# Moving stages of the attention pipeline between and within its steps

**Profile.** The page is one execution under the profiler, slowest core; times in us unless marked ns, Lnnn a source line. Parts: engine busy times, 40 slices in busy tenths (PEclk is TensorE's granted clock), DMA queues, the critical chain, the costliest instruction groups (busy, mean ns, idle before and its releaser), DMA issues. The chain is left out here.

```text
span 1967.3 us, 34008 instructions
## 1 busy us (share of the span) xinstructions
PE 1597.0 (81%) x11108; PEld 1431.6 (73%) x11108; DVE 1272.0 (65%) x2850; ACT 864.9 (44%) x1508; POOL 562.7 (29%) x635
## 2 busy tenths in 40 slices
PE   2699999999999999999994767966868566637990
PEld 2588988988889889889883556856757456637990
DVE  4466667666676667665635778588695755555765
ACT  2255566555564555655543433433324212523550
POOL 5422123122231221321212212213212212673551
PEclk9699999999999999999996766768878768558995
DMA  5200001000010000000000000000000000544548
GB/s 135 77 1 0 0 12 44 1 0 0 11 44 1 0 0 1 1 1 0 0 1 22 0 1 1 1 0 1 1 0 2 1 1 15 182 138 125 160 141 277
DMA packets 54934, 68.97 MB, mean 35 GB/s; under 512 B 10240, under 2 KB 47872, under 8 KB 54816
## 3 DMA queue, kind: packets, MB, share of 16 engines
q1 hardware_dynamic: 45216, 43.25, 7.3%
q0 software_dynamic: 8448, 23.15, 3.9%
q10 hardware_dynamic: 1152, 1.06, 0.2%
HBM read 42.05 MB, written 25.38 MB: 34 GB/s over the span
## 5 line engine op out<-in xcount | busy, mean ns | idle before, releaser
L599 PEld LDWEIGHTS ACC<-w_w,g_w 128*128 128x128 f32 x3072 | 389.4, 188 | 44.7 <-DVE g_w L457 18.6
L599 PE MATMUL ACC<-w_w,g_w 128*128 128x256 f32 x3072 | 405.4, 282 | 14.5 <-DVE g_w L457 14.1
L585 PE MATMUL MID<-h,w_w 128*128 128x512 f32 x1536 | 405.5, 399 | 11.0 <-DVE h L386 11.0
L311 ACT ACTIVATE g_w<-MID,col 128x512 fp32r<-128x512 f32 x256 | 176.4, 689 | 385.8 <-PE MID L585 378.7
L457 DVE TENSOR_TENSOR g_w<-gfull,g_w 128x512 fp32r<-128x512 f32 x256 | 179.6, 702 | 239.2 <-ACT gfull L312 239.0
L585 PEld LDWEIGHTS MID<-h,w_w 128*128 128x128 f32 x1536 | 271.3, 189 | 59.6 <-DVE h L386 12.0
L192 POOL TENSOR_SCALAR veps<-mv 128x4 f32<-128x4 f32 x64 | 24.5, 382 | 662.6 <-DVE mv L374 662.6
L312 ACT ACTIVATE gfull<-MID,col 128x512 f32<-128x512 f32 x256 | 174.5, 682 | 0.0
L206 POOL TENSOR_TENSOR x<-x,b_bc (+2 forms) x128 | 132.5, 1064 | 55.1 <-DVE hn L380 55.1
L386 DVE TENSOR_TENSOR h<-full,h 128x512 fp32r<-128x512 f32 x128 | 101.3, 791 | 54.6 <-ACT full L262 51.7
L949 ACT ACTIVATE qkv_t<-cv 128x512 f32<-128x512 f32 x48 | 30.2, 630 | 220.0 <-DVE cv L1103 220.0
(11 more groups left out here) (241 smaller groups left out, 2890.6 us busy)
## 6 DMA issues: line engine op xcount, KB each, us to landing
xs<-slots SPq DMA_DIRECT2D x80, 129.0 KB
st_w<-w SPq DMA_DIRECT2D x8, 1024.0 KB, 7.4
ys<-slot_out SPq DMA_DIRECT2D x16, 512.0 KB, 6.5
gu_w<-wgu SPq DMA_DIRECT2D x16, 256.0 KB, 4.1
out<-x SPq DMA_DIRECT2D x8, 512.0 KB, 7.2
dn_w<-wd SPq DMA_DIRECT2D x16, 128.0 KB, 4.7
slot_out<-y,dest_i POOLq DMA_INDIRECT x80, 2.6
slots<-pad SPq DMA_DIRECT2D x9, 129.0 KB
```

Source lines behind the costliest of these rows:

```text
L311: act.activation(g_w[:, m, HI, :], MID[m][:], ACT.Gelu, bias=column(l, 8 + f)).then_inc(gelu_done, 1)
L585: last = pe.matmul(MID[m][:], w1_w[:, a, h, fs], h2[par][:, b, h, :], start=(i == 0), stop=(i == 5))
L599: last = pe.matmul(o, g_w[:, m, a, tok], w2_w[:, b, f, :], start=(f == 0 and i == 0 and t % 2 == 0), stop=(f == NF - 1 and i == 2), skip_g ...
```

**Timings so far.**

- time, median of 3: 1967.91 us (1967.0 to 1969.02)
- time of the profiled execution: 1969.02 us
- its span: 1967.3 us
- granted TensorE clock, mean: 0.867
- PE, DVE, ACT, POOL busy in the span: 1597.0, 1272.0, 864.9, 562.7 us
- PE, DVE, ACT, POOL busy from 1200 to 1250 us: 42.25, 35.53, 19.44, 9.14 us
- the same, 1300 to 1350 us: 29.90, 47.29, 14.83, 10.59 us
- the same, 1400 to 1450 us: 38.89, 42.26, 22.31, 8.34 us
- the same, 1450 to 1500 us: 31.96, 37.63, 13.92, 12.84 us

**Computes.**

```python
q = silu(causal_depthwise_conv(x @ Wq.T, conv_q))      # k and v likewise
beta = sigmoid(x @ Wb.T)
# delta rule, q and k scaled to length 1, v and k_beta scaled by beta
attn = -(k_beta @ k.T) * tri_strict                     # 32 x 32 in a chunk
for i in range(1, 32):                                  # inverse of a triangular system
    attn[i] += attn[i] @ attn
attn += eye
u, w = attn @ v, attn @ k_beta
for each chunk:                                         # state S, 64 x 64
    u_new = u - w @ S
    o = q @ S + (q @ k.T * mask_causal) @ u_new
    S = S + k.T @ u_new
o = mix * o + (1 - mix) * v                             # mix = sigmoid(x @ Wmix.T)
h = h + (o * rsqrt(mean(o * o) + EPS) * norm_w) @ Wo.T
```

**Patch.** Stages move in the loops of three engines; no instruction is added or removed. ScalarE: the normalised tokens (`normed`) go from the end of step -4 into step -3, and together with the high part (`tokens_high`) behind `gate_out`; the copies of the solution (`u_out`) go to the end of the step. VectorE: the tokens' low part (`tokens_low`) goes from step -3 to step -2; the low part of the output and the addition to `x` (`out_low`, `add_out`) come one step earlier, at a later place of the step. TensorE: the token transposes (`turn_tokens`) go behind the projection. The list of steps ends one step sooner.

```diff
--- before.py
+++ after.py
@@ -678,7 +678,7 @@
     NB = NG // 2
     ORDER = (2, 3, 0, 1, 4, 5)
     SPAN, HALF, LAG, RING = 12, 6, 18, 3
-    FIRST, LAST = -6, SPAN * (NB - 1) + LAG + 17
+    FIRST, LAST = -6, SPAN * (NB - 1) + LAG + 16
 
     def group_at(s, rel):
 
@@ -1011,9 +1011,6 @@
             act.wait_ge(S["table"], 1)
 
             for s in range(FIRST, LAST):
-                m = group_at(s, -3)
-                if m is not None:
-                    tokens_high(m)
                 for i in range(2):
                     m = group_at(s, 4 + i)
                     if m is not None:
@@ -1024,6 +1021,10 @@
                         gate_out(m, p)
                         if p < 4:
                             square(m, p)
+                m = group_at(s, -3)
+                if m is not None:
+                    normed(m)
+                    tokens_high(m)
                 for p in range(NCH):
                     m = group_at(s, p - 1)
                     if m is not None:
@@ -1031,10 +1032,6 @@
                 m = group_at(s, 0)
                 if m is not None:
                     gates(m)
-                for k in range(2 * NC):
-                    b = batch_at(s, LAG + k)
-                    if b is not None:
-                        u_out(2 * b + k // NC, k % NC)
                 m = group_at(s, 4)
                 if m is not None:
                     sums_out(m)
@@ -1045,9 +1042,6 @@
                 m = group_at(s, 6)
                 if m is not None:
                     diagonal(m)
-                m = group_at(s, -4)
-                if m is not None:
-                    normed(m)
                 for gi in range(2):
                     b = batch_at(s, LAG + 5 + 4 * gi)
                     if b is not None:
@@ -1056,6 +1050,10 @@
                         b = batch_at(s, LAG + 8 + 4 * gi + h)
                         if b is not None:
                             out_high(2 * b + gi, h)
+                for k in range(2 * NC):
+                    b = batch_at(s, LAG + k)
+                    if b is not None:
+                        u_out(2 * b + k // NC, k % NC)
 
 
         @block.vector
@@ -1268,18 +1266,9 @@
                     b = batch_at(s, LAG + 4 + 4 * gi)
                     if b is not None:
                         mixed(2 * b + gi)
-                m = group_at(s, -3)
+                m = group_at(s, -2)
                 if m is not None:
                     tokens_low(m)
-                for gi in range(2):
-                    for h in range(2):
-                        b = batch_at(s, LAG + 9 + 4 * gi + h)
-                        if b is not None:
-                            out_low(2 * b + gi, h)
-                    for j in range(2):
-                        b = batch_at(s, LAG + 11 + 4 * gi + j)
-                        if b is not None:
-                            add_out(2 * b + gi, j)
                 for i in range(2):
                     m = group_at(s, 4 + i)
                     if m is not None:
@@ -1306,6 +1295,15 @@
                 m = group_at(s, 6)
                 if m is not None:
                     v_scaled(m)
+                for gi in range(2):
+                    for h in range(2):
+                        b = batch_at(s, LAG + 8 + 4 * gi + h)
+                        if b is not None:
+                            out_low(2 * b + gi, h)
+                    for j in range(2):
+                        b = batch_at(s, LAG + 10 + 4 * gi + j)
+                        if b is not None:
+                            add_out(2 * b + gi, j)
                 b = batch_at(s, 12)
                 if b is not None:
                     system(b)
@@ -1487,9 +1485,6 @@
                     b = batch_at(s, LAG + k)
                     if b is not None and k % NC:
                         earlier(2 * b + k // NC, k % NC)
-                m = group_at(s, -3)
-                if m is not None:
-                    turn_tokens(m)
                 for i in range(2):
                     m = group_at(s, 4 + i)
                     if m is not None:
@@ -1498,6 +1493,9 @@
                     m = group_at(s, p - 1)
                     if m is not None:
                         projection(m, p)
+                m = group_at(s, -3)
+                if m is not None:
+                    turn_tokens(m)
                 for p in range(4):
                     m = group_at(s, p + 1)
                     if m is not None:
```

**Forecast.** The attention stage was taken as bound by VectorE in steps 0 to 5 and a TensorE, VectorE, ScalarE, TensorE chain in steps 6 to 11; 30 + 6 - 3, about 33 us more, gave 2001 us, range 1973 to 2033.

**Outcome.** The kernel now needs 4.1% more time.

| | before | changed |
|---|---|---|
| time, median | 1968.47 us (1967.0 to 1969.43) | 2048.89 us (2042.83 to 2054.7) |
| span of the profiled execution | 1967.3 us | 2041.0 us |
| granted TensorE clock, mean | 0.867 | 0.849 |
| ratio | | 1.0409, 95% interval 1.0372 to 1.0445 |

A forecast was written before the change was run, and what follows sets the result against it.

The forecast's parts named there:

- the first half: Attention stage, steps 0 to 5: new VectorE waits of about 9 us for each of three to four blocks, some 30 us.
- the copies of u: Steps 10 and 11: next products wait 2 to 3 us each, up to 18 us in four blocks, a third counted.
- 3 back: One step less at the end and fewer VectorE token waits in step 9 give back a few microseconds, summed as 3.
- step 2: VectorE, after its taps, must wait for ScalarE's silu, square, first tap and copy, about 2.6 us.
- the copies of the diagonal blocks: Moving these diagonal copies ahead of the copies of u gives back 1 us.
- steps 3 and 4: Step 3: normalisation and token copies with transposes join VectorE's chain, some 5 us; step 4: key-query products wait, about 2 us.
- steps 8 and 9: Second half of a block: no new wait priced for the addition to x; step 9 was credited with fewer token waits.
- a gain in step 9: Fewer VectorE waits for token parts there, with one step less at the end, give back a few microseconds.
- The other side of the forecast: Step 9: VectorE saves about 5 us, TensorE no longer stands for normalised tokens; then about 1955 us; faster 0.17.
- one step less at the end: End of the list of steps: together with fewer token waits in step 9, gives back a few microseconds.
- five of a block's twelve steps: New waits were priced in steps 2, 3, 4, 10 and 11 of the attention block.

**Why the prediction was right on the side and wrong on the size.**

**The main cause.** The change took the time from 1968.47 to 2048.89 us, about 80 us, because VectorE now stands in front of its own ready work for results that ScalarE and TensorE make in the same step. VectorE's waits in the attention stage grew from 133.3 to 206.8 us, and these 73.5 us are all of the difference between the two traces (73.7 us). The largest single share is that of the output's low part and the addition to `x`: they were put one step earlier and ahead of VectorE's long pieces. Left in that step but put behind the long pieces, with all else as changed, the kernel took 2008.09 us (2.35% over the kernel before, where the changed one is 4.09% over it); put back to the next step, 2003.07 us (1.97%). So taking these pieces out gives back 2.1 of the 4.1 points, and 1.7 of those come from their place in the step alone; moved alone they cost 1.56% (1993.63 us against 1964.88). The rest comes from the other two parts, which alone cost 1.08% (token pieces: 1986.27 us) and 1.10% (copies of u last in ScalarE's step: 1984.03 us).

**The step that failed: the half of a block in which the solution runs.** A block of attention work has twelve steps: in steps 0 to 5 VectorE inverts the triangular systems, in steps 6 to 11 the solution runs. The forecast was 30 us for the first half over all blocks, 6 for the copies of u and 3 back, so about 3 us for the second half and the end. In the traces the inversion halves lost 30.2 us, or 33.8 with the stretch ahead of the first landmark, and the solution halves 40.3 us. So nearly all that is missing was lost where the sum had 3 us. That the first half's total agrees is partly luck: 9 us a block were forecast, and the three blocks lost 12.3, 16.3 and 1.6 us.

**Right: the side, and what VectorE would do in the first half.** It was said that no arithmetic goes, and that VectorE, which hardly idles in the half of a block with the triangular systems, would wait there. VectorE's busy time stayed at 1272 us; in the third block's inversion half 60.12 us of work came to fill 80.32 us instead of 59.47 in 63.99.

**Right in size: step 2 and the copies of the diagonal blocks.** The wait for silu, square, first tap and copy was put at 2.6 us; the changed kernel shows 2.65 us there. Putting the diagonal copies ahead of the copies of u was to give back 1 us; the wait for them, 1.14 us in the kernel before, is gone.

**Short: steps 3 and 4.** The added wait in step 3 was put at about 5 us and the wait shows 7.39: besides ScalarE's pieces the chain holds eight transposes on TensorE (1.97 us) and the wait for the output's transposes behind them (1.28 us). In step 4 only the first key product was counted, 2 us; VectorE waited 2.64 us for it, 3.43 us for the second one, which TensorE does behind it in order, and 1.69 us for the output product, where the kernel before had waited 1.64 us for a key product.

**Wrong: steps 8 and 9 had no term for the addition to `x`.** The sum priced the output's low part in steps 2 and 3 and left out the addition, which comes one step earlier as well. It also took ScalarE's copy to be long there when the low part's turn comes, which holds in the inversion half shown but not everywhere: over the stage the kernel before already waited 25.3 us for that copy, in nine places. The old place let VectorE do the tower's norm and the statistics while TensorE made the product; in the new one VectorE waits first:

```profile
1400.49 1.30 DVE L1217 TENSOR_TENSOR r<-v,bk 32x512 f32<-32x512 f32 x2
...
1403.80 1.49 PE L1351 MATMUL bk<-ident,hn 128*128 128x128 f32 x8 [4.48 <-ACT hn L918]
...
1406.72 3.62 PE L1442 MATMUL bk<-r,tt 128*32 128x64 f32 x32
...
1410.27 2.08 PE L1473 MATMUL bk<-wo_w,ow 128*128 128x256 f32 x12
...
1412.39 0.69 DVE L1252 TENSOR_TENSOR x<-x,bk 128x512 f32<-128x512 f32 x1 [10.59 <-PE bk L1473]
1412.99 1.67 DVE L1083 SCALAR_TENSOR_TENSOR x<-x,mv,lnf_sb 128x256 f32<-128x256 f32 x4
```

This is the changed kernel's timeline in step 9. VectorE's residual is ready at 1401.8 us, but TensorE stands 4.48 us for the normalised tokens, then has transposes, sums, solution and output product in its order; VectorE stands for 10.59 us with the norm (L1083) standing behind the wait. That norm did not need the product: in the kernel with these pieces last in the step VectorE starts it right behind the residual, and its wait is 5.41 us. In step 8 of the changed kernel VectorE waited 4.68 us in the same way. The two waits are 15.3 us, and the solution half around them grew by 20.0 us; over the whole stage the waits for this addition rose from 13.3 to 41.0 us.

**Wrong: the token pieces were booked as a gain in step 9.** Fewer waits of VectorE for them there, together with the shorter list of steps, were to give back 3 us. That wait did vanish (9.2 us in all), but it came back at the key products, which wait for the low parts: 53.2 us of waits against 37.6 with the token pieces alone moved, and that kernel took 1.08% more. The other side of the forecast, that TensorE would no longer stand for the normalised tokens, did not come about either: in the changed kernel that stand grew from 7.7 to 31.0 us.

**Short: the copies of u.** TensorE's stand of 2 to 3 us was forecast and is 2.30 us in step 11. But only a third of up to 18 us was counted, with the reason that VectorE partly has its own work. The move alone cost 19.2 us by the medians (1.10%), as much as the whole of the 18. The sum also had nothing for steps 6 and 7: with that move alone TensorE stood 3.09 us for the copies of one step 6. How the 19.2 us are spread over the steps was not measured.

**Wrong: the gain of one step less at the end.** From the last `tt` to the last addition to `x` the changed kernel took 79.05 us against 68.55, though its list of steps is one shorter; no gain is seen.

**Where TensorE's clock comes in.** The mean granted clock of the third block's solution half fell from 0.91 to 0.80, and TensorE's busy time there rose from 61.14 to 67.78 us with about the same instructions. Single pieces show the two levels: eight token transposes took 1.97 us after TensorE had stood 13.27 us, where at 1372.69 us of the kernel before they took 1.09 us with no stand ahead of them. The Trainium skill, "TensorE: Matmul & The Clock Gate", Part 1, says that the gate passes half of the pulses, 1.2 GHz of 2.4, once the engine has been idle; the trace agrees with that. How much of the 80 us is this slower clock was not separated by a run. For the place of the output pieces the traces do say something: from the changed kernel to the one with these pieces last in the step, the attention stage became 36.4 us shorter (559.5 to 523.1), while TensorE's busy time in it only went from 379.1 to 376.1 us (352.8 in the kernel before). So at most 3 of the 36 us that this place costs show as a busier TensorE.

What stays open: whether the parts cost more together than alone. Their sum is 3.74% and the whole 4.09%, and each of their intervals reaches 0.36 to 0.5 points to either side. The changed kernel with only the token pieces put back was not run.

**What to carry to other kernels.**

In a software pipeline where each engine runs its pieces in a fixed order, cost a moved piece by three things: when its input is ready in the other engines' order of the same step, what long ready work of its own engine stands behind it, and who waits for its result. A consumer of something made in the same step belongs behind the engine's long independent work, or a step later; here the place alone was worth 1.7% of the whole kernel. And go through every step in which the piece occurs: here the forecast priced new waits in five of a block's twelve steps, and the largest single wait, 10.59 us for an addition, was in a step where it had booked a gain.

**What the runs showed that was not expected.**

One trace is not enough to size a part. The executions of one and the same kernel differ by more than the trace of a part may show: the kernel before lay within 2.4 us beside the changed one and within 17.5 us beside the single parts; the changed kernel within 11.9 us, and the one with the copies of u alone moved within 11.6 us (1975.59 to 1987.22). That last one cost 19.2 us by the medians, but its profiled execution was the fastest of its four and only 6.6 us longer in its span than that of the kernel before.

Idle time of VectorE stands in for other idle time. With the output pieces alone moved, the waits for them grew by 32.4 us (12.9 + 19.5), but the waits for the solution's outputs shrank by 13.6 us, and the span of that trace grew by 21.8 us. Adding up the new waits without the ones they replace would have been too high.
